# A recommendation tower on one core: products through SBUF in four buffers, two `px` banks, a look-up bank of its own filled in two halves, later dense layers, and the last chunk of each block in plain fp32

### What does this kernel compute?

```python
e = jnp.stack([tbl_f[ids[:, f]] for f in range(39)], axis=1)      # (2048, 39, 16)
x = e
for W in (W0, W1):                                                # (128, 39*39), (128, 128*39)
    inter = (x[:, :, None, :] * e[:, None, :, :]).reshape(B, last * 39, 16)
    x = jnp.einsum('bid,hi->bhd', inter, W)
    outs.append(x.sum(axis=-1))
z = jnp.concatenate(outs, axis=-1)                                # (2048, 256)
h = jnp.concatenate([z, dense_ctx], axis=1)
h = jnp.maximum(h @ W_top1 + b_top1, 0.0)                         # 272 -> 512
h = jnp.maximum(h @ W_top2 + b_top2, 0.0)                         # 512 -> 256
y = h @ W_top3                                                    # 256 -> 1
```

### Which lines change?

Six things change. The products go to four slots in SBUF (`prod`) instead of two PSUM banks, and are made three chunks ahead instead of two. The sixth chunk of each block is no longer split: its product goes to `whole` (two buffers), and one fp32 matmul with the unsplit weights `w0f` takes it, without a `high` and a `low`. The two banks freed become a second `px` bank, so that a block's `convolve` waits for the copy of the block before last, and a bank `found` for the look-ups alone. The one-hot buffer is halved, a look-up is done in two halves in the second and fourth block of a tile instead of whole in the third, and the compares are spread over three blocks. The wait of `correlate` for the reduced look-up goes. The second and third dense layer are one period later and ahead of `correlate`, the second in `acc[1]` instead of `acc[0]`. In the diff below the set-up of weights (now five chunks split, one plain) and the first loads are left out; for the first two tiles `ops[:, 1]` serves as the second half of the one-hot buffer, and the first load into it waits for those look-ups.

```diff
-RING = 2
+SPLIT = CH - 1
+SLOTS, AHEAD = 4, 3
+COMPARE_AT = {(0, 1): 0, (0, 2): 1, (0, 3): 2, (0, 4): 3, (1, 3): 4, (1, 4): 5, (2, 1): 6, (2, 3): 7}
+LOOK_AT, KEEP_AT = (1, 3), (3, 4)
-L1_AT, L2_AT, L3_AT = 12, 13, 14
+L1_AT, L2_AT, L3_AT = 12, 14, 15
-        onehot = sb("onehot", [P, C, LOOK * TB], BF16)
+        onehot = sb("onehot", [P, C // 2, LOOK * TB], BF16)
+        prod = sb("prod", [P, SLOTS, COLS])
+        whole = sb("whole", [P, 2, COLS])
+        w0f = sb("w0f", [P, H])
-        ring = [ps(f"ring{n}", [P, COLS]) for n in range(RING)]
-        px = ps("px", [P, COLS])
+        px = [ps(f"px{n}", [P, COLS]) for n in range(2)]
+        found = ps("found", [P, COLS])
+        def slot(k, c):
+            return (SPLIT * k + c) % SLOTS
...
+            sp.wait_ge(looked, 2 * PAIR)
             load_ops(0, 1)
...
             # ScalarE, in a period: the last dense layers' copies go behind the copies of gram,
             # square(nxt) behind high(nxt, 3), x1 behind high(nxt, 4); no high(nxt, 5)
-                copy(hi[:, c, :], ring[c % RING][:, :]).then_inc(hi_ready, 1)
+                copy(hi[:, c, :], prod[:, slot(k, c), :]).then_inc(hi_ready, 1)
...
             # VectorE
-                wait(dve, lo_ready, count(it, CH * PB, CH * k + c - RING + 1))
-                dve.tensor_tensor(ring[c % RING][:, :], ops[:, b, n, columns(k)], ops[:, b, m, columns(k)], ALU.mult).then_inc(product, 1)
+                if c < SPLIT:
+                    wait(dve, lo_ready, count(it, SPLIT * PB, SPLIT * k + c - SLOTS + 1))
+                    dst = prod[:, slot(k, c), :]
+                else:
+                    wait(dve, layer0, count(it, PIECES * PB, PIECES * (k - 1)))
+                    dst = whole[:, k % 2, :]
+                dve.tensor_tensor(dst, ops[:, b, n, columns(k)], ops[:, b, m, columns(k)], ALU.mult).then_inc(product, 1)
...
             def make(it, k, c, more):
                 low(it, k, c)
-                if c + 2 < CH:
-                    multiply(it, k, c + 2)
+                if c + AHEAD < CH:
+                    multiply(it, k, c + AHEAD)
                 elif more:
-                    multiply(it, k + 1, c + 2 - CH)
+                    multiply(it, k + 1, c + AHEAD - CH)
+                if c == SPLIT - 1 and more:
+                    multiply(it, k + 1, AHEAD - 1)
...
             # TensorE
+            def look_up(it, t, g, half=None):
+                wait(pe, hot, lookups(it, t) + g + (half or 0) + 1)
+                if not half:
+                    wait(pe, look_kept, kept(it, t) + g)
+                chunks = range(C) if half is None else range(half * C // 2, (half + 1) * C // 2)
+                fields = len(in_groups(it, t)[g])
+                for n in range(fields):
+                    for c in chunks:
+                        src = onehots[c // (C // 2) if half is None else 0][0:KT, c % (C // 2), n * TB:(n + 1) * TB]
+                        op = pe.matmul(found[:, n * D * PARTS:(n + 1) * D * PARTS], src, ...
...
-                    wait(pe, x1_ready, count(it, PB, k))
+                    wait(pe, x1_ready, count(it, PB, k - 1))
...
+                    if c == SPLIT:
+                        wait(pe, product, count(it, CH * PB, CH * (k + 1)))
+                        pe.matmul(px[k % 2][:, :], w0f[:, :], whole[:, k % 2, :], start=False, stop=True).then_inc(layer0, 1)
+                        return
...
-                    if now and place == 1:
+                    if now and place == 0:
                         second_dense(s)
...
-                    if look:
-                        wait(pe, look_kept, lookups(it, t) + 1)
                     correlate(kx)
```

More of the change, by code:

```diff
@@ L144, in lookups, with kept @@
     def lookups(it, t):
+        return count(it, 2 * PAIR, 2 * t)
+    def kept(it, t):
         if isinstance(it, int) and it * PAIR + t < PAIR:
@@ L177, in build @@
         sqt = sb("sqt", [P, COLS])
-        hi = sb("hi", [P, CH, COLS], F32R)
-        lo = sb("lo", [P, CH, COLS], F32R)
+        prod = sb("prod", [P, SLOTS, COLS])
+        whole = sb("whole", [P, 2, COLS])
+        hi = sb("hi", [P, SPLIT, COLS], F32R)
+        lo = sb("lo", [P, SPLIT, COLS], F32R)
         x1 = sb("x1", [P, COLS])
@@ L186, in build @@
         wsq = sb("wsq", [P, H], F32R)
-        w0h = sb("w0h", [P, CH, H], F32R)
-        w0l = sb("w0l", [P, CH, H], F32R)
+        w0h = sb("w0h", [P, SPLIT, H], F32R)
+        w0l = sb("w0l", [P, SPLIT, H], F32R)
+        w0f = sb("w0f", [P, H])
         w1T = sb("w1T", [P, F, H])
@@ L211, in build @@
         id32, numb, own = c32[:, 0:P], c32[:, P:P + C], c32[:, P + C:P + C + QB]
-        ring = [ps(f"ring{n}", [P, COLS]) for n in range(RING)]
-        px = ps("px", [P, COLS])
+        onehots = [onehot[:, :, :], ops[:, 1, 0:2, :].bitcast(BF16).rearrange("p m (c n) -> p (m c) n", n=LOOK * TB)]
+        px = [ps(f"px{n}", [P, COLS]) for n in range(2)]
         acc = [ps(f"acc{n}", [P, COLS]) for n in range(2)]
         mid = ps("mid", [P, 3, COLS])
+        found = ps("found", [P, COLS])
         eT = nc.dram_tensor("eT", (2, F + WRAP, TB * D), F32, kind="Internal").ap()
@@ L312, in put_fields @@
                 n = t % 2
-                wait(sp, look_kept, lookups(it, t + 1))
+                wait(sp, look_kept, kept(it, t + 1))
                 wait(sp, gathered[n], landed(it, n, t))
@@ L325, in put_first @@
             def put_first(n):
-                sp.wait_ge(look_kept, lookups(0, n + 1))
+                sp.wait_ge(look_kept, kept(0, n + 1))
                 put_rows(n, GROUPED[0])
@@ L397, in period @@
                     load_dense(it, s)
-                there, s = of_pair(it, p, L3_AT + 1)
+                there, s = of_pair(it, p, L3_AT)
                 if there:
@@ L456, in _ @@
             act.wait_ge(w0_sum, 1)
-            copy(w0h[:, :, :], w0ab).then_inc(w0_high, 1)
+            copy(w0f[:, :], w0ab[:, SPLIT, :])
+            copy(w0h[:, :, :], w0ab[:, 0:SPLIT, :]).then_inc(w0_high, 1)
             act.wait_ge(wsq_low, 1)
@@ L464, in _ @@
             square(0, 0)
-            for c in range(CH):
+            for c in range(SPLIT):
                 high(0, 0, c)
@@ L480, in period @@
                         copy(z1h[:, n, :], acc[n][:, 0:TB]).then_inc(z1_hi, 1)
[L481 to L484, removed]
                 if more:
                     high(it, nxt, 2)
-                    square(it, nxt)
                 def first_relu(s, half):
@@ L500, in period @@
                     first_relu(s, 1)
[L501 to L507, removed]
                 if there or done:
@@ L518, in period @@
                     high(it, nxt, 3)
+                    square(it, nxt)
+                    high(it, nxt, 4)
                 if there:
                     wait(act, layer0, count(it, PIECES * PB, PIECES * (k + 1)))
[L521 to L524, removed]
+                    copy(x1[:, :], px[k % 2][:, :]).then_inc(x1_ready, 1)
                 mlp, s = of_pair(it, p, L1_AT)
@@ L539, in period @@
                     copy(gram[:, (kx // BLOCKS) % 2, :, b0 + 2 * n:b0 + BB], src).then_inc(gram_kept, 1)
+                mlp, s = of_pair(it, p, L2_AT)
+                if mlp:
+                    wait(act, l2_done, count(it, 1, s + 1))
+                    wait(act, stored, count(it, 16, 16 * s))
+                    for m in range(N2 // P):
+                        op = act.activation(h2[:, m, :], acc[1][:, m * ROWS2:(m + 1) * ROWS2], ACT.Relu, bias=bt2[:, m:m + 1])
+                    op.then_inc(h2_ready, 1)
+                mlp, s = of_pair(it, p, L3_AT)
+                if mlp:
+                    wait(act, l3_done, count(it, 1, s + 1))
+                    copy(y[:, :], acc[1][0:1, 0:ROWS2]).then_inc(y_ready, 1)
                 for n, at in enumerate(OUT0_AT):
@@ L567, in compare @@
                 span = in_groups(it, t)[g]
+                first = isinstance(it, int) and it * PAIR + t < PAIR
                 if chunks[0] == 0:
-                    wait(dve, idb_in, 16 * (lookups(it, t) + g + 1))
+                    wait(dve, idb_in, 16 * (kept(it, t) + g + 1))
                     wait(dve, looked, lookups(it, t) + g)
+                elif chunks[0] == C // 2:
+                    wait(dve, looked, lookups(it, t) + 1)
                 n = len(span) * TB
                 for c in chunks:
-                    op = dve.tensor_scalar(onehot[0:KT, c, 0:n], idb[0:KT, 0:n], numb[0:KT, c:c + 1], None, ALU.is_equal)
-                if chunks[-1] == C - 1:
+                    dst = onehots[c // (C // 2) if first else 0][0:KT, c % (C // 2), 0:n]
+                    op = dve.tensor_scalar(dst, idb[0:KT, 0:n], numb[0:KT, c:c + 1], None, ALU.is_equal)
+                if chunks[-1] == C - 1 or chunks[-1] == C // 2 - 1:
                     op.then_inc(hot, 1)
@@ L579, in keep_looked @@
                 span = in_groups(it, t)[g]
-                wait(dve, looked, lookups(it, t) + g + 1)
```

(73 more changed lines are left out.)

### What did one profiled run look like?

How to read it: one execution, slowest core, us unless ns; L and a number is a source line. 1 busy time by engine, 2 the same in 40 slices (tenths; PEclk the granted TensorE clock), 3 DMA queues, 4 the chain that set the end, 5 groups by cost and what they waited for, 6 DMA issues and landing times.

```text
span 853.6 us, 16758 instructions
## 1 busy us (share of the span) xinstructions
PE 701.3 (82%) x5568; PEld 599.1 (70%) x5568; DVE 641.9 (75%) x1061; ACT 541.6 (63%) x1163; POOL 498.5 (58%) x488
## 2 busy tenths in 40 slices
PE   1306867989799888989699887989699887999797
PEld 1305655878678777878578776878578776888686
DVE  4528789898769887798769887798779887788610
ACT  3015576777567684777567685777567685777642
POOL 6777777777777777647773777547773760000000
PEclk9998789999799997999899998999899998999799
DMA  6379896787929695697829695787929693654000
GB/s 169 55 152 249 153 173 144 143 155 149 151 55 148 149 152 122 135 146 159 152 53 151 143 160 112 139 150 150 160 49 142 152 151 96 141 140 124 1 5 1
DMA packets 209048, 109.46 MB, mean 128 GB/s; under 512 B 175596, under 2 KB 185001, under 8 KB 208886
## 3 DMA queue, kind: packets, MB, share of 16 engines
q1 hardware_dynamic: 193170, 104.52, 59.7%
q0 software_dynamic: 15488, 4.00, 6.2%
q10 hardware_dynamic: 356, 0.52, 0.3%
HBM read 99.00 MB, written 9.97 MB: 128 GB/s over the span
## 4 chain that ended last, share of the span: by engine, by line
PE 43%; DVE 21%; ACT 14%; issue 10%; SPq 5%; POOL 3%; DMA 3%; ACTq 0%; DVEq 0%; POOLq 0%
PE acc L780 13%; DVE lo L605 9%; PE mid L764 6%; PE px L736 5%; DVE ring L600 5%; PE acc L808 5%; PE px L737 4%; PE px L738 4%; ACT hi L430 4%; DVE onehot L573 4%; POOL emb L416 3%; ACT diag L515 3%; SPq L323 2%; SPq L345 2%; ACT sq L439 2%
## 5 line engine op out<-in xcount | busy, mean ns | idle before, releaser
L416 POOL DMA_INDIRECT emb<-in_tbl,idx x484 | 498.3, 1030 | 200.9 <-issue 145.2
L430 ACT ACTIVATE hi<-ring 128x512 fp32r<-128x512 f32 x384 | 229.5, 601 | 215.5 <-DVE ring L600 125.0
L605 DVE TENSOR_TENSOR lo<-ring,hi 128x512 fp32r<-128x512 f32 x384 | 263.1, 685 | 111.7 <-ACT hi L430 111.2
L600 DVE TENSOR_TENSOR ring<-ops 128x512 f32<-128x512 f32 x384 | 269.6, 702 | 44.7 <-DMA ops<-eT 26.9
L736 PE MATMUL px<-hi,w0h 128*128 128x512 f32 x384 | 160.0, 417 | 0.0
L780 PE MATMUL acc<-gram,w1T 128*128 128x128 f32 x1248 | 158.5, 278 | 0.2 <-ACT h L506 0.2
L780 PEld LDWEIGHTS acc<-gram,w1T 128*128 128x128 f32 x1248 | 149.4, 191 | 11.8 <-issue 8.3
L737 PE MATMUL px<-hi,w0l 128*128 128x512 f32 x384 | 153.1, 399 | 0.0
L738 PE MATMUL px<-lo,w0h 128*128 128x512 f32 x384 | 151.9, 396 | 0.0
L764 PE MATMUL mid<-diag,xT 64*128 64x160 f32 x1024 | 93.9, 326 | 57.9 <-ACT diag L515 34.7
L764 PEld LDWEIGHTS mid<-diag,xT 64*128 64x128 f32 x1024 | 78.1, 199 | 69.6 <-issue 64.9
(11 more groups left out here) (67 smaller groups left out, 627.3 us busy)
## 6 DMA issues: line engine op xcount, KB each, us to landing
ops<-eT SPq DMA_DIRECT2D x465, 156.0 KB
emb<-in_tbl,idx POOLq DMA_INDIRECT x484, 5.4
ops<-eT SPq DMA_DIRECT2D x155, 44.0 KB
eT<-emb SPq DMA_DIRECT2D x14, 312.0 KB
eT<-emb SPq DMA_DIRECT2D x14, 296.0 KB
idb<-in_idsT SPq DMA_DIRECT2D x16, 256.0 KB
w1T<-in_W1T SPq DMA_DIRECT2D x1, 2496.0 KB, 15.3
ops<-eT SPq DMA_DIRECT2D x24, 78.0 KB
```

Of the source, the lines that this page charges most:

```text
L416: pool.indirect_dma_start(out=emb[:, n, f, :], out_offset=None, in_=tables[f], in_offset=bass.IndirectOffsetOnAxis(ap=idx[:, n, f:f + 1], ...
L430: return act.activation(dst, src, ACT.Copy)
L600: dve.tensor_tensor(ring[c % RING][:, :], ops[:, b, n, columns(k)], ops[:, b, m, columns(k)], ALU.mult).then_inc(product, 1)
L605: dve.tensor_tensor(lo[:, c, :], ring[c % RING][:, :], hi[:, c, :].bitcast(F32), ALU.subtract).then_inc(lo_ready, 1)
```

### How fast was the old version?

| | |
|---|---|
| time, median of 3 runs | 855.2 us (855.19 to 855.21) |
| the profiled execution | 855.47 us, span 853.6 us |
| TensorE busy | 701.3 us (82%) |
| VectorE busy | 641.9 us (75%) |
| ScalarE busy | 541.6 us (63%) |
| GpSimd busy | 498.5 us (58%) |
| mean granted TensorE clock | 0.95 of full speed |
| DMA | 109.46 MB, mean 128 GB/s |

### What did the forecast say?

TensorE's program, with a few stalls, was taken to bound the kernel. Savings of 6 + 1.5 + 1.4 = 8.9 us per two tiles, 71 us over eight pairs, left 784 us; a little for moved waits made 787 us, range 767 to 820.

### What happened to the run time?

Slower: a run takes 3.2% more time than it did.

The changed kernel takes 883.87 us (median of four runs, 880.09 to 894.94) against 855.21 us: it is slower, by a ratio of 1.032 (95% interval 1.027 to 1.037; one disturbed run of the four is left out of the ratio). The profiled execution took 880.85 us, with a span of 879.0 us.

A forecast was written before the change was run, and what follows sets the result against it.

The forecast's parts named there:

- VectorE's running further ahead: In the periods: letting VectorE run further ahead was counted among the causes of 6 idle TensorE us going per two tiles.
- stalls: TensorE waiting 4.0 us for `h1l` (second dense layer) and 1.8 us, twice in two tiles, for the reduced look-up (`correlate`).
- clock: Stretch with the dense wait, granted clock 0.72: some 2 of 7.3 busy us lost, 1.5 us to be regained.
- the plain chunk: One fp32 matmul of about 0.51 us replaces three stepping in 0.69: saves 0.18 us a block, 1.4 in eight.
- 89.5 us and 8.7 idle us: Time taken for two tiles before the change, and TensorE's idle part of it, with TensorE busy for 80.8 us.
- 6 idle us: Part of TensorE's 8.7 idle us per two tiles expected to go through the dense, look-up, compare and run-ahead changes.
- The other side as it was told: Fp32 matmul costs 1.02 us against 0.69, 21 us over 64 blocks, stalls only move: 876 us; chance of slower 0.05.

### Why was the prediction wrong?

**The main cause.** The prediction said 787 us, faster; the kernel took 883.87 us, because the gathers of GpSimd became the path. Each gather went from 1030 to 1288 ns, and the 62 gathers of two tiles, with 0.30 us of issue between them, from 82.5 to 98.5 us, where the blocks of two tiles had needed 95.7. In the chain that ended last GpSimd has 70% and issue, most of it between gathers, 18%; before, GpSimd had 3%. With every second gather left out the changed kernel took 781.6 us, and the kernel before, treated in the same way, 854.86 us as ever: the gathers are the whole loss, and they cost nothing before.

**Why the gathers slowed.** In the changed kernel 154 gathers that started while VectorE worked on two inputs in SBUF took 1.0 us or more: 86 ended 0.94 us after a time about 0.12 us before the end of that instruction, 68 by a later one in a run without a pause. Two things in the change feed this. With the products in SBUF every `lo` (VectorE's subtraction of the rounded part from a product) has two SBUF inputs: gathers that started during a `lo` all took about 0.94 us before and 1.97 us in the mean after. With four slots and products three chunks ahead no product waits for the `lo` just issued, so VectorE's instructions follow each other every 0.60 us for several us, and a gather took up to 5.50 us in the periods, once 17.26 us. The first alone is mild: with the product buffers of the kernel before in SBUF and its waits kept, the gather took 1080 ns and stayed off the path, and the kernel 870.15 us. The second is what costs: one wait after each `lo`, nothing else changed, brought the gather from 1288 to 1114 ns and the time from 883.87 to 795.55 us, and the span fell by as much (84.3 us) as the gathers' time (84.2 us).

The number of inputs in SBUF is what told the gathers apart that started during a `lo`: before, with one such input, all 135 took under 1.0 us; after, with two, 74% took 1.0 us or more. The 163 that started after the change while VectorE was idle took 0.94 us in the mean and 0.96 at most. What in a gather waited, no run here separates.

**The step of the prediction that failed.** It added up TensorE, VectorE and ScalarE and left GpSimd out: it treated the move of the products from PSUM to SBUF as a move without a price, and VectorE's running further ahead as gain alone. What it put at nothing measured 0.26 us a gather, 125 us over 484 gathers. The page before had the warning: GpSimd was busy for 77% of every stretch up to 360 us (the column before the clock), with 0.30 us of issue between gathers, which is an engine without a pause.

```profile
core 0: us, PE busy (x) PEld busy (x) DVE busy (x) ACT busy (x) POOL busy (x), PEclk, DMA share, GB/s
260.00:360.00 100.00, 90.13 (x710) 77.27 (x709) 81.93 (x136) 69.18 (x153) 76.93 (x76) 0.95 0.75 138
```

The 82.5 us of 62 gathers left a margin of 14% in the 95.7 us that two tiles took, and a gather longer by a quarter used it up. At their old length the gathers would not have stood in the way: the span after, 879.0 us, less the 125 us is 754 us, an estimate of what the gathers alone would have allowed, and it lies under the forecast.

**The sum of the other terms came out, in part by luck.** The prediction took 71 us off for stalls, clock and the plain chunk. With the gathers out of the way 73 us went. The stalls it named are gone or small: `correlate` idles 0.7 us in all instead of 57.9, the second dense layer 2.4 us instead of 25.8, and TensorE ran at a granted clock of 1.00 between 160 and 660 us, where it had been 0.95 to 0.97. But the plain fp32 chunk does not save 0.18 us a block. It was priced at 0.51 us, from four rows of 128x256 fp32 that together took 1.02 us; but those matmuls, like the plain chunk's, have two rows each in the trace (32 rows for 16 matmuls, as 128 rows for 64), so the four rows were two matmuls, and 512 columns cost 1.02 us by them. Measured is a step of 0.86 us against 0.69 us for the three fp32r matmuls, 0.17 us more a block, about 11 us over 64 blocks. So the waits and the clock gave some 84 us, not 60. The prediction had read 89.5 us and 8.7 idle us as two tiles; from block to block two tiles took 95.7 us, with TensorE idle for 11.1 of them, and with every second gather left out 85.5 us, with 1.3 idle. It counted 6 idle us as gone, and 9.7 went. The two errors, some 22 us too good for the plain chunk and some 24 us too little for the waits and the clock, nearly cancelled.

**The other side as it was told** (the fp32 matmul at twice its price, 876 us) had the price nearly right and the mechanism wrong, and that 876 us lie near the measured time is chance: the plain chunk is off the path in the slow kernel, and with half the gathers its 11 us are paid for several times over.

**What stays open.** With its product buffers in SBUF the kernel before lost 15 us, while the gathers were off its path. The loss came from 316 us on, where the mean granted clock was 0.93; at 0.96 two tiles had taken 95.9 us, against 95.7 in the kernel before at that clock, though the rounding copy took 633 ns instead of 601. Why the clock fell is open. So is why, of the 154 gathers named above, 68 waited over more than one instruction of VectorE, and 52 for one although VectorE went on without a pause.

### What carries over to other kernels?

Before a tensor is moved from PSUM to SBUF, look at which VectorE instructions get two SBUF inputs by it, and at what GpSimd does meanwhile: here gathers that started during a `lo` went from 0.94 to 1.97 us in the mean, and GpSimd had a margin of only 14%, though its busy share was 58% (its gathers and the gaps between them took 82.5 of every 95.7 us). Pauses in one engine's program can be worth keeping; a wait after each `lo`, which seems to only slow VectorE down, took 10% off the changed kernel (883.87 to 795.55 us). And when a sum of terms is drawn up, give every engine its floor per tile, the untouched ones too, ask what the change does to each floor, and compare the forecast with the largest. Take the stretch that stands for a tile from one instruction to the same instruction a tile later.

### What did the runs show of the hardware that was not expected?

- In the changed kernel, between 60 and 760 us, 68 gathers that started during a VectorE instruction with two SBUF inputs waited over at least one more instruction: six of them took 5.50 us, over nine instructions, and one 17.26 us, against 0.94 us while VectorE was idle. Another 86 over 1.0 us waited for the one instruction alone, 52 of them although the next with two SBUF inputs came without a pause. One wait after each `lo` (a step of 0.72 us from a `lo` to the next product instead of 0.60) brought the longest in the periods down to 2.02 us.
- A single instruction of another kind did not always end the wait: the gather of 17.26 us lasted over a reduction from PSUM and several compares, and the one from 441.35 us over a compare (0.47 us). The gather before it, from 438.57 us, took 2.47 us; 0.94 us before its end is 440.10 us, when a compare and then a subtraction from PSUM followed.
- The rounding copy of ScalarE took 633 ns in the mean from SBUF and 601 ns from PSUM (128x512, fp32).
- The 64 plain fp32 matmuls (128x512) are 128 rows in the trace; the next matmul started 0.86 us after one of them, against 0.23 us for one of fp32r.
